# Differences of neighbouring embeddings made by two fp32 TensorE products with shift matrices instead of DMA copies and a VectorE subtraction

**Profile.** One profiled execution on the slowest core, in us unless ns is written; L12 is line 12 of the kernel. 1 busy time (PEld: TensorE's weight loads), 2 busy tenths in 40 slices (PEclk: granted clock), 3 DMA queues, 4 the chain that ended last, 5 costly groups with the idle time before them and its releaser, 6 DMA issues.

```text
span 677.7 us, 21892 instructions
## 1 busy us (share of the span) xinstructions
PE 526.1 (78%) x7139; PEld 401.1 (59%) x7139; DVE 537.4 (79%) x3176; ACT 485.3 (72%) x3650; POOL 297.5 (44%) x533
## 2 busy tenths in 40 slices
PE   3677788888888888888888888888888888888631
PEld 2455566666666666666666666666666666666510
DVE  6556888888888888888888888888888888887675
ACT  1577777777777777777777777777777777777711
POOL 2243444545444444544444545444444544444341
PEclk9999999999999999999999999999999999997555
DMA  7000000000000000000000000000000000000000
GB/s 203 4 2 6 5 7 10 10 10 10 11 9 4 9 10 10 10 9 11 6 6 10 11 9 10 10 10 4 9 9 11 10 11 9 7 6 10 9 8 12
DMA packets 15591, 9.07 MB, mean 13 GB/s; under 512 B 1330, under 2 KB 15348, under 8 KB 15476
## 3 DMA queue, kind: packets, MB, share of 16 engines
q1 hardware_dynamic: 15476, 7.67, 4.1%
HBM read 3.48 MB, written 2.10 MB: 8 GB/s over the span
## 4 chain that ended last, share of the span: by engine, by line
PE 59%; ACT 32%; issue 4%; DVE 3%; DMA 1%; POOL 1%; POOLq 0%; SPq 0%; DVEq 0%
PE U L886 15%; PE ZP L890 13%; ACT guess L393 10%; PE DN L886 8%; PE Z L886 7%; ACT HF L386 7%; ACT h_near L387 6%; PE TA L886 5%; PE TA L959 5%; PE Z L890 3%; PE DN L959 2%; PE ZP L886 1%; ACT post_g L407 1%; ACT xn_hi L397 1%; ACT post_a_hi L397 1%
## 5 line engine op out<-in xcount | busy, mean ns | idle before, releaser
L886 PEld LDWEIGHTS Z<-guess,wh_parts 128*128 128x128 bf16 x3069 | 161.4, 105 | 216.6 <-issue 176.3
L393 ACT ACTIVATE guess<-ZP 128x4 f16<-128x4 f32 x1024 | 177.1, 173 | 136.5 <-PE ZP L890 133.1
L890 PE MATMUL ZP<-h_near,wh_low 128*128 128x4 f16 x1023 | 168.1, 164 | 110.0 <-ACT h_near L387 105.1
L473 DVE TENSOR_TENSOR h_lo<-HF,guess 128x4 f16<-128x4 f32 x1024 | 164.6, 161 | 108.9 <-ACT HF L386 89.0
L886 PE MATMUL Z<-guess,wh_parts 128*128 128x4 f16 x3069 | 226.2, 167 | 0.0
L387 ACT ACTIVATE h_near<-Z 128x4 f16<-128x4 f32 x1024 | 173.4, 169 | 0.0
L890 PE MATMUL Z<-h_lo,wh_low 128*128 128x4 f16 x1023 | 167.8, 164 | 0.0
L386 ACT ACTIVATE HF<-Z 128x4 f32<-128x4 f32 x1024 | 161.9, 158 | 1.5
L913 PEld LDWEIGHTS <-wh_low 128*128 128x128 f16 x1023 | 140.9, 138 | 8.0
L925 PEld LDWEIGHTS <-wh_low 128*128 128x128 f16 x1023 | 106.5, 104 | 0.0
L315 POOL TENSOR_TENSOR n_r<-n_mv,p_mhalf 128x1 f32<-128x1 f32 x64 | 35.1, 549 | 67.5 <-DVE n_mv L492 67.5
(11 more groups left out here) (197 smaller groups left out, 1327.2 us busy)
## 6 DMA issues: line engine op xcount, KB each, us to landing
result<-X SPq DMA_DIRECT2D x32, 64.0 KB, 1.5
emb_before<-emb SPq DMA_DIRECT2D x32, 62.0 KB
X<-x SPq DMA_DIRECT2D x3, 512.0 KB, 6.2
emb_before<-emb SPq DMA_DIRECT2D x32, 2.0 KB
X<-x SPq DMA_DIRECT2D x1, 448.0 KB, 4.2
w<-w_up_t SPq DMA_DIRECT2D x1, 256.0 KB, 2.7
w<-w_down_t SPq DMA_DIRECT2D x1, 256.0 KB, 3.5
wmats<-window_mats SPq DMA_DIRECT2D x1, 192.0 KB, 4.5
```

Of the source, the lines that this page charges most:

```text
L393: nc.scalar.activation(guess[par][:, cols], ZP[:, cols], ACT.Tanh).then_inc(guess_ready, 1)
L473: nc.vector.tensor_tensor(h_lo[par][:, cols], HF[:, cols], guess[par][:, cols], ALU.subtract).then_inc(hlo_ready, 1)
L886: return nc.tensor.matmul(dst, stationary, moving, start=start, stop=stop, skip_group_check=True)
L890: return nc.tensor.add_instruction(mybir.InstMatmult(name=nc.get_next_instruction_name(), start_tensor_calc=start, stop_tensor_calc=stop, ...
```

**Old kernel.**

| | before |
|---|---|
| median of 3 runs | 679.78 us (679.56 to 680.23) |
| profiled execution: its time, its span | 679.53 us, 677.7 us |
| TensorE: matmuls, weight loads busy | 526.1 us (78%), 401.1 us (59%) |
| VectorE busy | 537.4 us (79%) |
| ScalarE busy | 485.3 us (72%) |
| GpSimd busy | 297.5 us (44%) |
| granted TensorE clock, mean | 0.957 |
| chain that ended last | PE 59%, ACT 32%, issue 4%, DVE 3%, DMA 1%, POOL 1% |

**Task.**

```python
def _L0_attn_ref(x, Wi, bi, Wh, bh):          # B=64, T=64 are not used; x is (4, 1024, 128)
    xi = jnp.einsum('btd,hd->bth', x, Wi) + bi
    def step(h, xt):
        h_new = jnp.tanh(xt + h @ Wh.T + bh)
        return (h_new, h_new)
    ...
def _L1_attn_ref(embeddings, guidance_trajectories):
    diffs = embeddings[:, 1:, :] - embeddings[:, :-1, :]
    ...
    windows = diffs[:, jnp.clip(idx, 0, S - 2), :]      # the 8 last differences of each position
    mag = jnp.linalg.norm(windows, axis=-1, keepdims=True)
    normed = jnp.where(mag > EPS_MAG, windows / mag, 0.0)
    mag_weights = jnp.tanh(mag * 2.0)
    ...
x = x + 0.5 * _L0_ffn_ref(_layernorm(x), L0_ffn_w_up, L0_ffn_w_down)
x = x + _L0_attn_ref(_layernorm(x), ...)
x = x + 0.5 * _L0_ffn_ref(_layernorm(x), L0_ffn_w_up, L0_ffn_w_down)
x = x + 0.5 * _L1_ffn_ref(_layernorm(x), ...)
x = x + _L1_attn_ref(_layernorm(x), L1_attn_guidance_trajectories)
x = x + 0.5 * _L1_ffn_ref(_layernorm(x), ...)
```

**Patch.** The two copies into emb_before and the subtraction diff = emb - emb_before are gone. GpSimd builds three 128x128 fp32 matrices once, in tile r = 1, turn 22. TensorE multiplies them with the embeddings in fp32: the rows of the tile before give the first 4 rows' neighbours (turn 3, for r = 2 there is none and the tile's own first rows stand in), the tile itself gives the rest (turn 8, behind a wait for emb). The sum lies in columns 128 to 255 of the idle Z bank, and ScalarE's Square and VectorE's unit read it there. The bias product of the next tile moves from turn 4 to turn 18.

```diff
--- before.py
+++ after.py
@@ -127,8 +127,8 @@
                   xb=sb("n2_xb", [P, D]))
         e_bn, e_mv, e_r = sb("e_bn", [P, 6]), sb("e_mv", [P, 3]), sb("e_r", [P, 1])
         emb = [sb(f"emb{i}", [P, D]) for i in range(2)]
-        emb_before = sb("emb_before", [P, D])
-        diff = sb("diff", [P, D])
+        minus_four, minus_before = sb("minus_four", [P, P]), sb("minus_before", [P, P])
+        minus_same = sb("minus_same", [P, P])
         sq_junk = sb("sq_junk", [P, D])
         mag2, mag, magc, irec, imag = (sb(n, [P, 1]) for n in ("mag2", "mag", "magc", "irec", "imag"))
         mw, c1, c2, rsum = (sb(n, [P, 1]) for n in ("mw", "c1", "c2", "rsum"))
@@ -159,13 +159,13 @@
                 S[s + n] = sem(s + "_" + n)
         for n in ("lnbn", "lnmv", "lnve", "lnr", "xn", "xnT", "xnhi", "xnlo", "hT", "x2",
                   "n1bn", "n1mv", "n1ve", "n1r", "n1t", "n1xb", "x4", "ebn", "emv", "eve", "er", "emb",
-                  "shift", "diff", "mag2", "mag", "magc", "irec", "imag", "mw", "c1", "unit", "unitT",
+                  "diff", "mag2", "mag", "magc", "irec", "imag", "mw", "c1", "unit", "unitT",
                   "uhi", "ulo", "dots", "th", "omt", "rec0", "rec1", "ex", "exhi", "exlo", "infl", "rsum", "c2",
                   "vn", "v", "vhi", "vlo", "win", "wden", "wrec", "wscale", "x5", "n2bn", "n2mv", "n2ve", "n2r",
                   "n2t", "n2xb", "x6",
                   "z", "h", "near", "zp", "guess", "hlo", "xi", "xi16", "stored",
                   "in_x0", "in_x1", "in_x", "in_up", "in_down", "in_id", "in_mask", "in_r", "in_b1", "in_b", "in_g", "in_i16", "in_c", "in_ln",
-                  "split", "abs", "thr_sum", "thr", "tern", "below", "gprep", "gps", "gpe", "ones",
+                  "split", "abs", "shift_parts", "shifts", "thr_sum", "thr", "tern", "below", "gprep", "gps", "gpe", "ones",
                   "pconst", "bsplit", "biased", "ones16", "lnready", "pads", "passed_sp"):
             S[n] = sem(n)
         z_ready, h_ready, hlo_ready = S["z"], S["h"], S["hlo"]
@@ -206,6 +206,10 @@
                     (TILES + 1, "traj"): 4, (TILES + 2, "last"): 5}
             return [(r, stage, k) for _, r, stage, k in sorted(placed, key=lambda e: (e[0], rank[e[1], e[2]]))]
 
+        def step_of(r):
+
+            return Z[1 - r % 2][:, P:2 * P]
+
         def unit_bank(r):
 
             return DN[:, 0:P] if r == TILES + 1 else T
@@ -218,18 +222,9 @@
         @block.sync
         def _(sp):
             def moves(r, par, k, only=None):
-                _, _, traj, last = stages(r, only)
-
-                n_b, n_c = r - 1, r - 2
+                last = stages(r, only)[3]
+                n_c = r - 2
                 row, col = (r - 3) * P, (r - 3) * D
-                if k == 6 and traj:
-                    after(sp, "emb", n_b)
-                    sp.dma_start(emb_before[BATCH:P, :], emb[par][0:P - BATCH, :]).then_inc(S["shift"], 16)
-                    if r == 2:
-                        sp.dma_start(emb_before[0:BATCH, :], emb[par][0:BATCH, :]).then_inc(S["shift"], 16)
-                if k == 12 and traj and r - 1 < TILES:
-                    after(sp, "diff", n_b)
-                    sp.dma_start(emb_before[0:BATCH, :], emb[par][P - BATCH:P, :]).then_inc(S["shift"], 16)
                 if k == 10 and last:
                     after(sp, "x6", n_c)
                     sp.sem_inc(S["passed_sp"], 1)
@@ -300,6 +295,16 @@
                 nc.gpsimd.tensor_tensor(bias_rows[:], bpart[:, 0, :], bpart[:, 1, :], ALU.add).then_inc(S["bsplit"], 1)
                 pool.wait_ge(S["bsplit"], 9)
                 nc.gpsimd.tensor_tensor(bias_rows[:], bias_rows[:], bpart[:, 2, :], ALU.add).then_inc(S["biased"], 1)
+
+            def shift_matrices():
+                for m, c in ((minus_before, P - BATCH), (minus_same, 0)):
+                    nc.gpsimd.tensor_scalar(m[:, 0:BATCH], id32[:, c:c + BATCH], -1.0, None,
+                                            ALU.mult).then_inc(S["shift_parts"], 1)
+                    nc.gpsimd.memset(m[:, BATCH:P], 0.0).then_inc(S["shift_parts"], 1)
+                nc.gpsimd.tensor_scalar(minus_four[:, 0:BATCH], id32[:, 0:BATCH], 1.0, None,
+                                        ALU.mult).then_inc(S["shift_parts"], 1)
+                nc.gpsimd.tensor_tensor(minus_four[:, BATCH:P], id32[:, BATCH:P], id32[:, 0:P - BATCH],
+                                        ALU.subtract).then_inc(S["shifts"], 1)
 
             def g_low(s, n, half):
 
@@ -354,6 +359,8 @@
                     root(ln_r[:], ln_mv[:, 2:3], p_mhalf[:], "lnve", "lnr", n_pre)
                 if k == 22 and r == 0:
                     bias_parts()
+                if k == 22 and r == 1:
+                    shift_matrices()
                 if k == 25 and first:
                     root(F["post"]["rms"][:], F["post"]["ss"][:], p_half[:, 0:1], "postss", "postrms", n_a)
                 if k == 29 and first:
@@ -424,7 +431,7 @@
                     gelu_full("pre", n_pre, 1)
                 if k == 12 and traj:
                     after(act, "diff", n_b)
-                    nc.scalar.activation(sq_junk[:], diff[:], ACT.Square, accum_out=mag2[:]).then_inc(S["mag2"], 1)
+                    nc.scalar.activation(sq_junk[:], step_of(r), ACT.Square, accum_out=mag2[:]).then_inc(S["mag2"], 1)
                 if k == 13 and first:
                     gelu_high("post", n_a, 0)
                 if k == 14 and first:
@@ -648,9 +655,6 @@
                                                        ALU.add).then_inc(S["x6"], 1)
                 if k == 10 and prepared and r >= 0:
                     add_eps(fp["mv"], "premv", "preve", r + 3)
-                if k == 11 and traj:
-                    after(dve, "shift", 32 * n_b)
-                    nc.vector.tensor_tensor(diff[:], emb[pb][:], emb_before[:], ALU.subtract).then_inc(S["diff"], 1)
                 if k == 13 and prepared and r >= 0:
                     ffn_den("pre", r + 3)
                     ffn_scale("pre", r + 3)
@@ -671,7 +675,7 @@
                     nc.vector.tensor_scalar(c1[:], mw[:], igscale[:], (1.0 - GUIDE) * LO, ALU.mult,
                                             ALU.mult).then_inc(S["c1"], 1)
                     after(dve, "imag", n_b)
-                    nc.vector.tensor_scalar(unit[:], diff[:], imag[:], None, ALU.mult).then_inc(S["unit"], 1)
+                    nc.vector.tensor_scalar(unit[:], step_of(r), imag[:], None, ALU.mult).then_inc(S["unit"], 1)
                 if k == 16 and traj:
                     nc.vector.tensor_scalar(v[:, D:D + 1], mw[:], LO, None, ALU.mult)
                 if k == 17 and pre:
@@ -998,7 +1002,17 @@
                     if r == 1:
                         pe.wait_ge(S["gprep"], 17)
                     transpose(F["pre"]["xs"][:], "x2" if first else "prexs", r if first else r + 2, "prexsT", T_pre)
-                if k == 4 and pre and r > 0:
+                if k == 3 and traj:
+                    if r == 2:
+                        after(pe, "shifts", 1)
+                    else:
+                        mm(step_of(r), minus_before[:], emb[1 - par][:], True, False)
+                if k == 8 and traj:
+                    after(pe, "emb", r - 1)
+                    if r == 2:
+                        mm(step_of(r), minus_same[:], emb[par][:], True, False)
+                    mm(step_of(r), minus_four[:], emb[par][:], False, True).then_inc(S["diff"], 1)
+                if k == 18 and pre and r > 0:
                     if r == 1:
                         pe.wait_ge(S["ones16"], 1)
                         pe.wait_ge(S["biased"], 1)
```

**Outcome.** New time over old: 1.0157, so slower.

| | before | after |
|---|---|---|
| median of 4 runs | 679.67 us (679.56 to 680.23) | 690.48 us (690.37 to 690.59) |
| profiled span | 677.7 us | 688.6 us |
| TensorE: matmuls, weight loads busy | 526.1, 401.1 us | 558.9, 432.8 us |
| VectorE busy | 537.4 us | 535.0 us |
| granted TensorE clock, mean | 0.957 | 1.0 |

The kernel is slower: the ratio of after to before is 1.0157, 95% interval 1.014 to 1.0175, or 10.8 us. Names in the rows: a step begins with the ZP matmul, and its last product adds h_lo's part to Z. From ZP ScalarE makes guess, a first estimate; HF is the tanh of Z in fp32, h_near the same in fp16, and h_lo = HF - guess.

A forecast was written before the change was run, and what follows sets the result against it. The prediction took the recurrence's chain of small steps to bound the kernel where the change acts. Its terms summed as 679.8 + 4.7 + 0.6 - 1.3 = 683.8 us, range 678.4 to 687.5.

The forecast's parts named there:

- the recurrence's chain bounds the loop: In the loop's 30 tiles: small steps set the time, so removing VectorE's subtraction and the copies gives nothing.
- a product of two records 0.27 us apart takes 0.53 us: In turns with an fp32 product: TensorE is held about 0.53 us, plus 0.04 for wh_low's load, against 0.49 free.
- a product costs 0.08 us: In the loop's product turns: ZP comes 0.08 us late and the step behind it moves along, straight into the time.
- 4.7 + 0.6 us: In the loop: 59 turns at 0.08 us make 4.7 us, and the first tile's two products in one turn add 0.6.
- The 0.6 us for the first tile with both products in one turn: In the first tile with products: its two products in one turn were to add 0.6 us.
- the sum needs no other term in the loop: In the loop: only the products' 4.7 and 0.6 us were added to the time.
- the bias product in turn 18 and the shift matrices cost nothing: In turn 18 and on GpSimd: the moved bias product and building the shift matrices should cost nothing.
- the wait for the copy in the tail gives 1.3 us back: In the tail: VectorE no longer waits for the copy, rsum starts about 1.3 us earlier and everything behind follows.
- The strongest way to the other side: In the loop: second weight load hides, product fits the slack, only the tail's 1.3 us show: 678.5 us; no own chance.

**Why the prediction was wrong: the main mechanism right, its cost too small, two costs missing.**

The main cause of the loss is that each fp32 product holds TensorE longer than a turn of the recurrence leaves free. A step (the time from one HF, the tanh that ends a step, to the next) took 0.75 us instead of 0.607 us behind each of the two products. Steps are numbered within a tile, and the product of turn 3 lengthens step 4, that of turn 8 step 9. With the two products running unread and the old copies, subtraction and reads put back, the kernel took 689.66 us against 679.58 us before; with the product of turn 3 left out of the changed kernel it took 685.39 instead of 690.48 us.

- **That the recurrence's chain bounds the loop and the removed copies and subtraction give nothing there**: right. With copies and subtraction in the loop and no product the recurrence took 625.43 us, and 625.50 us in the kernel before; in the kernel with the product of turn 3 left out and no copies, no step was shorter by over 0.01 us. The subtraction lay in VectorE's idle time.
- **That a product of two records 0.27 us apart takes 0.53 us, with 0.04 us for the load behind it, and runs past the 0.49 us to the next ZP matmul, the first product of a step**: right that it runs over, but its 0.57 us were met by luck, as neither term was. The second record starts 0.36 us behind the first and ZP 0.21 us behind the second. The 0.27 us was a mean over four records of the kernel before, which start 0.38, 0.21 and 0.21 us behind each other.
- **That a product costs 0.08 us**: this step failed, the term was too small. It measured 0.14 us, in two parts. ZP came 0.10 us late, as the product starts only 0.02 us behind the last product of the step, from which the 0.49 us were counted. And the sum took the lateness of ZP for the whole: the last product of the step follows ZP, and came 0.153 us instead of 0.115 us behind it. With each product cut into halves of 64 columns ZP was on time, 0.49 us, and this second part alone was left, 0.035 us a step. It lies in the first wh_parts matmul behind ZP. An explanation would be that in a normal turn its weights are loaded while TensorE waits for h_near, but the rows do not show this, as the load is recorded from the start of ZP on in both kinds of turn; the reason stays open. The two product steps cost 4.07 + 4.62 = 8.7 us over all tiles, where 4.7 + 0.6 us had been reckoned. The 0.6 us for the first tile with both products in one turn was right (0.57).
- **That the sum needs no other term in the loop**: missed. Two terms are lacking. VectorE's unit reads the difference from PSUM and takes 338 instead of 275 ns; it lies right ahead of h_lo in a step that was already held up by it (0.710 us), so all of it counts: 1.85 us. And a late step changes which of VectorE and GpSimd comes first: VectorE's post_den falls behind the start of GpSimd's n_xb instead of ahead of it, so that VectorE is held until n_xb ends: 0.04 us a tile, 1.13 us, gone when the product of turn 3 was left out. In one tile (r = 16) VectorE's write of X fell behind GpSimd's pre_g_parts in the same way and cost 0.38 us; why it started late there stays open.
- **That the bias product in turn 18 and the shift matrices cost nothing**: right, both were in the kernel whose recurrence took 625.43 us.
- **That the wait for the copy in the tail gives 1.3 us back**: right in place and size, 33.6 us behind the last HF before and 32.4 us after. With the products only behind the recurrence the kernel took 678.33 us against 679.58 us before, ratio 0.9981.
- **The strongest way to the other side, that the second weight load hides behind the first half and the product ends within the slack**: it does not end within it. Only the product with half the columns did, 0.11 us shorter than 0.57 us.

In numbers: 8.7 us for the products, 1.85 for the read, 1.13 for the collision in step 6 and 0.57 in step 10 (0.38 of it the collision in one tile), less 0.1 in other steps, make the 12.1 us of the loop; less 1.2 us of the tail they make the 10.9 us by which the profiled spans differ.

The Trainium skill bears on two of these terms. The Trainium skill, "VectorE: DVE Perf Modes", section "The perf-mode tier table", has fp32 tensor_scalar at two elements a cycle from SBUF. Its section "Mode 2×_2P — use both read ports for one tensor" says that this mode needs SBUF, as PSUM has one read port for VectorE. By an estimate from the page's 0.96 GHz 128 elements would take 67 ns more from PSUM, and the trace agrees: 338 - 275 = 63 ns. The Trainium skill, "SBUF — State Buffer", section "Who interferes with whom", says that VectorE and GpSimd share a pair of ports under an exclusive lock. By that rule post_den waits for the end of n_xb, and the trace agrees: the two ended at 301.80 and 301.79. The Trainium skill, "TensorE: Matmul & The Clock Gate", section "Weight-path perf modes — Fast Weight Load (FWL) and DoubleRow", says that fast weight loads are not used for fp32. The trace has the loads of one fp32 product over 0.50 us; whether the missing fast load is the reason no run here shows.

**What to carry to other kernels.**

In a loop bound by a chain of small steps, an engine's average idle share says little: measure the gap from the last small instruction to the next one and set the whole length of the inserted work, both fp32 records with their weight loads, against it. Count also what comes later behind the small instruction once it no longer waits, here 0.04 us on top of 0.10 us, look at each reader whose operand moves to PSUM, and at instructions of two engines that start close to each other, here 10 ns apart, as a late step can turn their order. The same replacement can pay where nothing runs beside it: behind the loop it took 1.3 us off a wait for a transfer, and 1.2 us off the time.

**What the runs showed that was not expected.**

- Cutting an fp32 product in two by columns, 64 in each of two turns, left 0.035 us of lateness in each instead of 0.14 in one, and none of it at ZP; the part that does not shrink is estimated at 0.36 of 0.57 us.
- A step that is late by 0.14 us turned the order of a VectorE and a GpSimd instruction that had been 10 ns apart, and cost 0.04 us more two steps later; with two late steps in a row it was 0.11 us. In one tile of the loop another such pair, 0.13 us apart in all others, was turned too and cost 0.38 us; what turned it is not shown.
- The granted clock fell to 0.5, which is 1.2 of 2.4 GHz, with no change of the step. In the run with the unread products it was 1.0 from 100 to 200 us and 0.50 to 0.52 in each 100 us from 300 to 600 us, with TensorE's matmuls recorded busy for 86 to 87 of each 100 us throughout, and the median step was 0.607 us in both stretches. In the kernel before it was 0.77 from 610 to 627 us and 0.5 from 627 us on, so it fell still within the recurrence, which ended at 644 us; the step stayed at 0.607 us.
